# Softmax denominators of an attention: four sums of six chunks, with one add of each on VectorE

## What was changed

Before, GpSimd made four sums of four chunks (three adds each) and four sums of two chunks (one add each), 16 adds a step, and TensorE took them in two rounds of four products. Now there are four sums of six chunks. In each, VectorE adds the last two chunks into a buffer `pair`, three slots after the last of them in its own order, and GpSimd adds the first four chunks and then `pair`: four adds on GpSimd and one on VectorE for each sum, 16 and 4 a step. TensorE takes the four sums in one round, at the end. The `sums` buffers are six used in rotation instead of eight fixed ones. The diff without some lines of declarations:

```diff
@@ -1171,16 +1171,22 @@
     VN = values_width(hd)
     RING, PROBS, LAG = 3, 16, 4
     PACE = 8
-    SUMS = 8
+    SUMS = 6
     O_RING = 2
     ROUNDS = NCH // SIDES
 
-    LONG = SIDES * SIDES
-    ADDS, DENS = 3 * SIDES + SIDES, 2
+    GROUP = ROUNDS
+    OWN_CHUNKS = GROUP - 2
+    ADDS = SIDES * OWN_CHUNKS
 
     def added(c):
 
-        return 3 * (c // 4) + max(c % 4, 1) if c < LONG else 3 * SIDES + (c - LONG) // 2 + 1
+        return OWN_CHUNKS * (c // GROUP) + max(c % GROUP, 1)
+
+    def by_pool(c):
+        return c % GROUP < OWN_CHUNKS
+
+    PAIR_AT = [GROUP * i + GROUP - 1 + 3 for i in range(SIDES)]
     M_BUFS, GB = (3, 1) if APART else (2, 2)
     PIECE = hd * NQ // P
     DP = 112
@@ -1259,7 +1265,7 @@
 
     value_rounds = [at(SIDES * r + SIDES - 1 + LAG if APART else 2 * SIDES * (r // 2 + 1) + LAG)
                     for r in range(ROUNDS - 1)] + [at(END)]
-    den_rounds = [at(LONG + 2 * SIDES - 1)] if APART else []
+    pair_adds = [at(lag) for lag in PAIR_AT] if APART else []
     step_ends, copies = at(END), at(END)
     den_ends, stores = (at(DEN_END), at(DEN_END + 1)) if APART else ({}, at(END + 1))
     LAST_END = DEN_END if APART else END
...
...
@@ -1331,21 +1339,26 @@
             if not APART:
                 return
             for g in range(STEPS):
-                for c in range(LONG + 2 * SIDES):
-                    n, into = NCH * g + c, sums[:, c // 4 if c < LONG else SIDES + (c - LONG) // 2, :]
-                    first = c % (4 if c < LONG else 2)
-                    if first == 0:
-                        continue
-                    pool.wait_ge(exp_done, n + 1)
-                    if first == 1:
-                        if g >= 1:
-
-                            pool.wait_ge(den_summed, (DENS + 1) * (g - 1) + (1 if c < LONG else 2))
-                        one = prob[:, (n - 1) % PROBS, :]
-                    else:
-                        pool.wait_ge(paired, ADDS * g + added(c) - 1)
-                        one = into
-                    pool.tensor_tensor(into, one, prob[:, n % PROBS, :], ALU.add).then_inc(paired, 1)
+                for i in range(SIDES):
+                    into = sums[:, (SIDES * g + i) % SUMS, :]
+                    for k in range(1, OWN_CHUNKS + 1):
+                        n = NCH * g + GROUP * i + k
+                        if k < OWN_CHUNKS:
+                            pool.wait_ge(exp_done, n + 1)
+                            other = prob[:, n % PROBS, :]
+                        else:
+
+                            pool.wait_ge(pair_added, SIDES * g + i + 1)
+                            other = pair[:, (SIDES * g + i) % 2, :]
+                        if k == 1:
+                            if SIDES * g + i >= SUMS:
+
+                                pool.wait_ge(den_summed, 2 * ((SIDES * g + i - SUMS) // SIDES) + 1)
+                            one = prob[:, (n - 1) % PROBS, :]
+                        else:
+                            pool.wait_ge(paired, ADDS * g + OWN_CHUNKS * i + k - 1)
+                            one = into
+                        pool.tensor_tensor(into, one, other, ALU.add).then_inc(paired, 1)
 
         @block.sync
         def _(sp):
@@ -1470,15 +1483,15 @@
                                    start=(r == 0), stop=False, skip_group_check=True)
                 mm.then_inc(weighed, SIDES)
 
-            def sum_weights(g, r):
-
-                pe.wait_ge(paired, ADDS * g + (3 * SIDES if r == 0 else ADDS))
-                if r == 0 and g >= 1:
+            def sum_weights(g):
+
+                pe.wait_ge(paired, ADDS * (g + 1))
+                if g >= 1:
 
                     pe.wait_ge(d_copied, g)
                 for i in range(SIDES):
-                    mm = pe.matmul(psD[COL * i:COL * (i + 1), 0:TB], ones[:], sums[:, SIDES * r + i, :],
-                                   start=(r == 0), stop=False, skip_group_check=True)
+                    mm = pe.matmul(psD[COL * i:COL * (i + 1), 0:TB], ones[:], sums[:, (SIDES * g + i) % SUMS, :],
+                                   start=True, stop=False, skip_group_check=True)
                 mm.then_inc(den_summed, 1)
 
             def last_chunk(g, ps, w):
@@ -1501,13 +1514,10 @@
                 for r in range(ROUNDS):
                     for g in value_rounds[r].get(n, ()):
                         weigh(g, r)
-                for r, rounds in enumerate(den_rounds):
-                    for g in rounds.get(n, ()):
-                        sum_weights(g, r)
                 for g in step_ends.get(n, ()):
                     last_chunk(g, psO, values(g, NCH - 1)).then_inc(weighed, 1)
                 for g in den_ends.get(n, ()):
-                    sum_weights(g, DENS - 1)
+                    sum_weights(g)
                     last_chunk(g, psD, tail_ones[:]).then_inc(den_summed, 1)
 
         @block.scalar
@@ -1540,10 +1550,12 @@
                         act.wait_ge(weighed, n - PROBS + 1)
                         if APART:
                             g, c = divmod(n - PROBS, NCH)
-                            if c < NCH - 1:
+                            if c == NCH - 1:
+                                act.wait_ge(den_summed, 2 * (g + 1))
+                            elif by_pool(c):
                                 act.wait_ge(paired, ADDS * g + added(c))
                             else:
-                                act.wait_ge(den_summed, (DENS + 1) * (g + 1))
+                                act.wait_ge(pair_added, SIDES * g + c // GROUP + 1)
                     act.activation(prob[:, n % PROBS, :], psS[:, n % RING, 0:TB], ACT.Exp, scale=scale).then_inc(exp_done, 1)
                     for m in items_at(n):
                         take_upper(m)
@@ -1608,9 +1620,23 @@
                 dve.wait_ge(combined, (SIDES - 1) * (u + 1))
                 dve.wait_ge(rec_back, 16 * (u + 1))
                 dve.tensor_tensor(whole[:], whole[:], rec, ALU.mult).then_inc(divided, 1)
+
+            def add_pair(g, i):
+
+                n = NCH * g + GROUP * (i + 1) - 1
+                dve.wait_ge(exp_done, n + 1)
+                k = SIDES * g + i
+                if k >= 2:
+
+                    dve.wait_ge(paired, OWN_CHUNKS * (k - 1))
+                dve.tensor_tensor(pair[:, k % 2, :], prob[:, (n - 1) % PROBS, :], prob[:, n % PROBS, :],
+                                  ALU.add).then_inc(pair_added, 1)
             for n in range(-1, LAST_SLOT):
                 for m in items_at(n) if n < SLOTS else ():
                     item(m)
+                for i, adds in enumerate(pair_adds):
+                    for g in adds.get(n, ()):
+                        add_pair(g, i)
                 for u in head_at(n, T_DEN):
                     invert(u)
                 for c in range(1, SIDES):
```

More of the change, by code:

```diff
@@ L1295, in attention @@
         combined = sem("combined")
+        pair_added = sem("pair_added")
         QS, KS = qk.QS, qk.KS
@@ L1306, in attention @@
             sums, D = sb("sums", [P, SUMS, TB]), sb("D", [P, O_RING, TB])
+            pair = sb("pair", [P, 2, TB])
             ones, tail_ones = sb("ones", [P, COL]), sb("tail_ones", [P, COL])
```

## The computation

```python
def _L2_attn_ref(x, w_qkv, w_out, b_out, w1, wv, w2, ln1_g, ln1_b, ln2_g, ln2_b):
    H, HD = 8, 32
    B, N, D = x.shape                      # 2, 3136, 64
    qkv = x @ w_qkv.T
    q, k, v = jnp.split(qkv, 3, axis=-1)   # then to heads
    sim = jnp.einsum('bhid,bhjd->bhij', q, k) * HD ** (-0.5)
    attn = jax.nn.softmax(sim, axis=-1)
    o = jnp.einsum('bhij,bhjd->bhid', attn, v)
    ...
```

## Baseline

| | before |
|---|---|
| time, median of 3 | 2415.73 us |
| the profiled execution | 2414.2 us, span of its slowest core 2412.3 us |
| mean granted clock of that core | 0.904 |
| first attention, from its first GpSimd add | from 600.84 us, about 1,110 us |
| 1100 to 1200 us: TensorE, VectorE, ScalarE, GpSimd busy | 97.81, 77.38, 63.23, 94.13 us |
| granted clock there | 1.00 |

### One profiled run, no edit

The page is one execution under the profiler, slowest core; times in us unless marked ns, Lnnn a source line. Parts: engine busy times, 40 slices in busy tenths (PEclk is TensorE's granted clock), DMA queues, the critical chain, the costliest instruction groups (busy, mean ns, idle before and its releaser), DMA issues. The chain is left out here.

```text
span 2412.3 us, 46061 instructions; the slowest of 8 cores (2388.8 to 2412.3 us)
## 1 busy us (share of the span) xinstructions
PE 2114.4 (88%) x15663; PEld 1312.6 (54%) x15663; DVE 1611.8 (67%) x3990; ACT 1358.3 (56%) x3013; POOL 1148.2 (48%) x1039
## 2 busy tenths in 40 slices
PE   7799999458999999999999999999386996899983
PEld 4677777145555555555555555555145554555542
DVE  4688878356778777787877778785234663677842
ACT  2688888112666666666666666666122552366661
POOL 3112120001999999889999999999102002000000
PEclk9899999556999999999999999999675996699995
DMA  5232221202112122021211212010303000121101
GB/s 175 38 54 48 45 44 29 40 18 56 40 27 67 40 54 53 23 71 26 71 37 54 53 41 67 17 54 13 100 6 69 1 1 16 23 29 31 27 20 27
DMA packets 101009, 102.61 MB, mean 43 GB/s; under 512 B 71287, under 2 KB 89496, under 8 KB 97768
## 3 DMA queue, kind: packets, MB, share of 16 engines
q1 hardware_dynamic: 100776, 99.67, 18.3%
HBM read 44.37 MB, written 26.63 MB: 29 GB/s over the span
## 5 line engine op out<-in xcount | busy, mean ns | idle before, releaser
L1574 DVE TENSOR_REDUCE a_part_max<-a_psM 128x1 f32<-128x448 f32 (+1 forms) x1600 | 983.6, 672 | 302.2 <-PE a_psM L1440 301.7
L1547 ACT ACTIVATE a_prob<-a_psS 128x448 f32<-128x448 f32 (+1 forms) x1800 | 821.2, 541 | 361.6 <-PE a_psS L1454 356.5
L1440 PE MATMUL a_psM<-a_KS,a_QS 96*128 96x448 f32 (+1 forms) x1792 | 661.2, 391 | 25.7 <-DVE a_part_max L1574 13.3
L1454 PE MATMUL a_psS<-a_QS,a_KS 97*128 97x448 f32 (+1 forms) x1800 | 672.7, 390 | 9.4 <-DMA a_QS<-a_neg 3.7
L1348 POOL TENSOR_TENSOR a_sums<-a_sums,a_prob 128x448 f32<-128x448 f32 x448 | 522.4, 1166 | 64.2
L1348 POOL TENSOR_TENSOR a_sums<-a_prob 128x448 f32<-128x448 f32 x448 | 510.2, 1158 | 33.6 <-ACT a_prob L1547 33.5
L1454 PEld LDWEIGHTS a_psS<-a_QS,a_KS 97*128 97x128 f32 x1800 | 337.7, 189 | 266.2 <-ACT a_prob L1547 142.9
L1440 PEld LDWEIGHTS a_psM<-a_KS,a_QS 96*128 96x128 f32 (+1 forms) x1792 | 335.2, 191 | 117.9 <-DVE a_part_max L1574 75.3
L1469 PE MATMUL a_psO<-a_prob,a_V 128*32 128x448 f32 (+1 forms) x3456 | 396.8, 541 | 0.0
L525 ACT ACTIVATE na_S<-na_S,na_low 112x280 f32<-112x280 f32 x448 | 223.4, 524 | 42.0 <-DVE na_low L557 39.8
L459 PE MATMUL na_psT<-ident,na_S 112*100 112x112 f32 (+1 forms) x1344 | 203.0, 263 | 15.0 <-ACT na_probT L513 12.2
(11 more groups left out here) (290 smaller groups left out, 1933.1 us busy)
## 6 DMA issues: line engine op xcount, KB each, us to landing
scratch_a_part<-a_O SPq DMA_DIRECT2D x56, 224.0 KB
a_sides<-scratch_a_part SPq DMA_DIRECT2D x8, 1568.0 KB, 7.4
scratch_na_qk<-room SPq DMA_DIRECT2D x14, 448.0 KB, 3.0
na_QS<-scratch_na_qk SPq DMA_DIRECT2D x64, 98.0 KB
na_KS<-scratch_na_qk SPq DMA_DIRECT2D x64, 98.0 KB
a_KS<-a_k_hi SPq DMA_DIRECT2D x16, 392.0 KB
a_QS<-a_q_hi SPq DMA_DIRECT2D x16, 392.0 KB
scratch_a_den<-a_D SPq DMA_DIRECT2D x224, 1.8 KB
```

The lines of the kernel that those rows point to most:

```text
L1440: mm = pe.matmul(psM[0:QC, bank + i, 0:KB], QS[u % qk.bufs][SPLIT_ROWS, QC * c:QC * (c + 1)], KS[u % qk.bufs][SPLIT_ROWS, KB * kb:KB * (kb ...
L1454: pe.matmul(psS[:, n % RING, 0:TB], KS[u % qk.bufs][r, P * c:P * (c + 1)], QS[u % qk.bufs][r, TB * s:TB * (s + 1)], start=True, stop=True) ...
L1547: act.activation(prob[:, n % PROBS, :], psS[:, n % RING, 0:TB], ACT.Exp, scale=scale).then_inc(exp_done, 1)
L1574: dve.tensor_reduce(part_max[0:QC, seg[0] % 2, at:at + len(pairs)], psM[0:QC, bank:bank + len(pairs), 0:KB], AX.X, ALU.max).then_inc(item_ ...
```

## Expected

The prediction took GpSimd to bound the first attention: 2416 us, plus 34 us of gaps and 78 us of holds, less some 13 us of absorbed starvation, gives 2515 us, 4% slower, between 2468 and 2575 us.

## Measured

Change in run time: +4.8%.

The kernel after took 2530.41 us in the median of 9 runs (2525.42 to 2557.93), the kernel before 2417.62 us beside it. The ratio is 1.0477, 95% interval 1.046 to 1.0495: 4.8% slower. In some executions of any of these kernels the cores of one die show a lower granted clock and the time is a few per cent longer, so every ratio and its interval here is taken from the other executions alone. In the profiled execution, of 2525.4 us, the span of the slowest core is 2523.6 us, 111.3 us more than the 2412.3 us of before. GpSimd's adds of the first attention run from 601.67 to 1809.49 us, 1207.8 us; before they ran from 600.84 to 1700.84 us, 1100.0 us. So 107.8 of the 111.3 us lie in that stage.

A forecast was written before the change was run, and what follows sets the result against it.

The forecast's parts named there:

- GpSimd bounds the stage: First attention, about 1,110 us of the span: GpSimd's 16 adds a step set the pace, 19.8 us a step.
- The halved products return nothing: TensorE, first attention: four of eight denominator products a step removed, 26 us in all, no gain while GpSimd sets the pace.
- Four more adds a step that continue a sum and so stand behind their own last add: GpSimd, first attention: 12 adds a step instead of 8 continue a sum, each paying a 0.14 us gap, 34 us.
- VectorE's adds hold GpSimd: First attention: each of four new VectorE adds a step holds GpSimd about 0.35 us, 1.4 us a step, 78 us.
- VectorE would be about 90% busy: First attention: VectorE rises from 77% by 0.6 to 1.1 us an add, leaving maxima late now and then.
- the sum 34 + 78 - 13 = 99 us: First attention: continued-sum gaps 34 us plus holds 78 us, less 13 us of starvation, added to 2416 us for 2515 us.
- A slower GpSimd starves less for ScalarE's exponentials: GpSimd, first attention: a slower GpSimd absorbs some 13 us of its starvation by the exponentials.
- The way to a faster kernel, 2390 us: First attention: TensorE and ScalarE set the pace, gaps and holds are elastic, 26 us return; chance of within 2% 0.14.

## Review

### Why the prediction was right, and where it missed

The kernel got slower by 4.8%, to 2530 us; 2515 us was forecast, within 2468 to 2575 us. The main cause of the outcome: GpSimd sets the pace of the first attention, its 896 adds were left to it, and each of VectorE's 224 new adds holds it. With those adds alone put into the kernel before (392 of their 448 columns, read by nothing) the kernel took 2487.5 us, 69 of the 113 us, 49 of them longer GpSimd adds and 18 more waiting for ScalarE; with one-tile maxima of 0.61 us at the same places instead it was only 10 us slower than before. The rest is the longer chain of GpSimd's sums, which costs 34 us, and its new waits for VectorE, 36.5 us, against 12 us of earlier waits for ScalarE that went.

- **GpSimd bounds the stage: right.** The 107.8 us by which the stage grew are, to the rounding, GpSimd's own: its 896 adds became 49 us longer (1041 to 1090 us), more of them continue a sum (+34.4 us), it waits 36.5 us for VectorE, and the 11.8 us that it waited for ScalarE went. It was read from the idle column of GpSimd's groups, not from its 94% of busy time: what looked like 6% of slack was mostly the 0.14 us between an add and the next one of its own sum.

- **The halved products return nothing: right.** With the new sums but without VectorE's adds (a chunk of each sum is then missing) the kernel was 1.6% slower than before (1.1 to 2.1%), though TensorE had half the denominator products; its matmuls waited 75.6 us for GpSimd in front of them, where the kernel before waited 5.2 us at the same instruction. TensorE's 98% of busy time in the profile was no sign that it was the limit.

- **Four more adds a step that continue a sum and so stand behind their own last add, forecast 34 us: right.** With the new sums but without VectorE's adds the gaps grew by 31.6 us, 0.143 us each before and after, and the kernel was 39 us slower (27 to 50). In the changed kernel the gaps grew by 25.9 us, as some give way to waits for VectorE. The forecast counted the gap alone; an add that starts a sum also overlaps the recorded end of the one ahead by some 0.04 us, and losing that cost another 8.5 us, which makes 34.4 us.

- **VectorE's adds hold GpSimd, forecast 78 us: right in kind, 29 us too large.** GpSimd's 896 adds grew by 49 us, 0.22 us for each VectorE add and not 0.35. With VectorE's adds replaced by one-tile maxima they were back at 1040 us, and the changed kernel went from 2530 to 2470 us. The forecast scaled the hold of 784-wide adds, 0.5 to 0.7 us from two places of the trace, by width. The GpSimd adds that overlap one of the 32 such adds in the kernel before are 17.0 us longer than the usual 1.143 us each, 0.53 us an add; by width that is 0.30 us, so the two places explain a part of the excess. The rest is not shown by a run of its own: a part of each 0.61 us add may fall into GpSimd's 0.14 us gap, or run while GpSimd waits.

  The Trainium skill, page "SBUF — State Buffer", section "SBUF: two separate sides", says that VectorE and GpSimd share one pair of SBUF ports under an exclusive lock, taken by a VectorE instruction with two SBUF inputs against a GpSimd one that reads SBUF, and that whichever starts first keeps it for the whole instruction. The trace agrees in the main: a VectorE add that began during one of GpSimd took 1.42 us instead of 0.61, and a GpSimd add that began during one of VectorE took 1.52 us instead of 1.14. The VectorE add of 1.42 us ended 0.48 us after the GpSimd one, less than the 0.61 us it takes alone, so the turns are not quite exclusive by the recorded times. The condition of two inputs fits too: the one-input maximum left GpSimd's busy time at 1033.5 us (1032.6 before); but it also writes one column where the add writes 448, so these runs do not part the second input from the wide write.

- **The step that was missing: GpSimd now depends on VectorE.** The forecast said only that VectorE would be about 90% busy (85% from 800 to 1350 us) and its maxima late now and then. GpSimd waited 36.5 us for the pair sums. Part of that wait seems to be the same turn-taking seen from the other side: with the pair add two slots earlier the waits fell to 15.1 us, busy time rose by 8.4 us, and the time stayed (2528 us). With maxima in place of the adds GpSimd still waited 17.2 us. So the sum 34 + 78 - 13 = 99 us came close to the measured 113 us partly by luck: a term too large by 29 us stood against one of 36.5 us that was left out.

- **A slower GpSimd starves less for ScalarE's exponentials, forecast 13 us back: right.** Its waits for ScalarE behind the first add fell from 11.8 us to nothing.

- **The way to a faster kernel, 2390 us, did not happen.** It held that TensorE and ScalarE set the pace, so that GpSimd's gaps and holds cost nothing and the 26 us of saved products come back. With the new sums but without VectorE's adds the gaps kept their 0.143 us each and the kernel got slower.

What stays open: how the 113 us divide exactly between the hold and the late pair, since each turns into the other. The runs bound it: 61 us go when the adds no longer hold GpSimd, 27 to 50 us stand without any VectorE add. Open too is what the granted clock adds to the late pair: it was 0.97 from 800 to 1350 us, 1.00 before, and 0.53 in one stretch of 3.6 us in which VectorE's maxima and then its pair came late; no run separates it.

### What to carry to other kernels

Before a second engine is asked to help the one that sets the pace, look whether any work leaves that engine: here GpSimd kept its 16 adds a step, and the helper got four more, which only saved products on an engine that had time. An add of two SBUF tiles on VectorE was not free for the busy GpSimd: about 0.22 us of GpSimd for a 448-wide add. Such a price can be read where the two engines already meet in the trace, over all such places and not over two. GpSimd, at 94% with idle time made up mostly of gaps behind its own adds, was as good as full. Where independent adds were turned into a chain, each came 0.18 us later, 0.14 us of gap and 0.04 us of lost overlap.

### What the runs showed of the hardware

VectorE's 448-wide maximum over SBUF took 609 ns and its add of two such tiles 608 ns at the least. Put 224 times beside GpSimd's 896 adds, the first left them at 1042 us (count times mean; 1041 before), the second brought them to 1090 us and was itself delayed to 939 ns in the mean. Not expected was that both sides pay: VectorE paid 939 - 608 = 331 ns an add, 74 us over 224 adds, and GpSimd 49 us. GpSimd's independent adds followed each other every 1.10 us, those that continue a sum every 1.28 us.
